# A recurrence fused with a feed-forward block: the linear terms of a step regrouped over VectorE, ScalarE and GpSimd

### What does this kernel compute?

```python
def _derivative(q, p, drive, coupling, bias):
    dq = q - q ** 3 / 3.0 - p + drive + jnp.tanh(q) @ coupling.T + bias
    dp = EPSILON * (q + ALPHA - BETA * p)
    return dq, dp

def _rk4_step(q, p, drive, coupling, bias):      # four derivatives a step
    dq1, dp1 = _derivative(q, p, ...)
    dq2, dp2 = _derivative(q + 0.5 * DT * dq1, p + 0.5 * DT * dp1, ...)
    dq3, dp3 = _derivative(q + 0.5 * DT * dq2, p + 0.5 * DT * dp2, ...)
    dq4, dp4 = _derivative(q + DT * dq3, p + DT * dp3, ...)
    q_next = clip(q + DT / 6.0 * (dq1 + 2 * dq2 + 2 * dq3 + dq4), -20, 20)
    p_next = clip(p + DT / 6.0 * (dp1 + 2 * dp2 + 2 * dp3 + dp4), -20, 20)

# q_trace: q after each of the 256 steps; then, by rows of 512:
h = fwht(q_trace * SU_ug) / 64
h = silu(h @ W_gate.T * (Wscale_gate * 64)) * (h @ W_up.T * (Wscale_up * 64))
h = fwht(h * SU_dp) / 64
out = x + h @ W_down.T * (Wscale_dp * 64)
```

### Which lines change?

ScalarE makes the squares for the cubic, and the factors of the old VectorE products move into constants (`CUBIC`). The linear rest of each stage is written out in the step's own `p`, the drive and the states of the earlier stages: ScalarE makes nine scaled copies a step (four of `p`, three of `r_clip`, two of `r[1]`), apart from the two copies for the next `p` from `r[2]` and `r[3]`; GpSimd adds them, with the drive, in five sums a step and a clamp of `p`, six operations: sums of 3 x 32 columns (stages 0 and 1), 2 x 32 (stage 2) and 32 (stages 2 and 3). Each of GpSimd's stages begins with a wait for VectorE's cubic of that stage. VectorE loses the squares and the two partial sums `r_acc`.

```diff
+CUBIC = [f32(AQ[0] + AQ[0] / A[0]), AQ[1], AQ[2], f32(AQ[3] + 2)]
+R0_TO_1 = f32(AQ[0] / A[1] - E[0] * AQ[0])
...
+P_FACTORS = [-KEEP[0], -KEEP[1], -KEEP[2], 1 + P_SELF]
+R0_FACTORS = [R0_TO_2, R0_TO_3, P_FROM[0] * AQ[0]]
+R1_FACTORS = [R1_TO_3, P_FROM[1] * AQ[1]]
...
 # ScalarE, stage i, behind the four tanh
-                if i < 3:
-                    act.activation(p_drive[:, i, :], src, ACT.Copy,
-                                   scale=c * AQ[i]).then_inc(pdrive_ready[i], 1)
...
-                    act.activation(p_decay[:, i, :], p[:, i, :], ACT.Copy,
-                                   scale=c * BETA).then_inc(pdecay_ready[i], 1)
-                act.activation(p_part[:, i, :], src, ACT.Copy,
-                               scale=P_FROM[i] * AQ[i]).then_inc(ppart_ready[i], 1)
+                act.activation(q_sq[:, i, :], src, ACT.Square,
+                               scale=(AQ[i] / 3) ** 0.5 * AQ[i] / S).then_inc(sq_ready[i], 1)
                 if i == 0:
-                    act.activation(p_part[:, 4, :], p[:, 0, :], ACT.Copy,
-                                   scale=P_SELF).then_inc(pself_ready, 1)
+                    act.wait_ge(p_ready, now)
+                    for f, factor in enumerate(P_FACTORS):
+                        act.activation(p_terms[:, f, :], p[:, :], ACT.Copy,
+                                       scale=factor).then_inc(pterms_ready, 1)
                 if i == 1:
-                    act.wait_ge(push_ready[0], now)
+                    for f, factor in enumerate(R0_FACTORS):
+                        act.activation(r0_terms[:, f, :], r_clip[:, :], ACT.Copy,
+                                       scale=factor).then_inc(r0terms_ready, 1)
+                    act.wait_ge(rest_ready, now)
+                    act.wait_ge(base_ready[0], now)
                     q_high(now, at)
+                if i == 2:
+                    for f, factor in enumerate(R1_FACTORS):
+                        act.activation(r1_terms[:, f, :], r[:, 1, :], ACT.Copy,
+                                       scale=factor).then_inc(r1terms_ready, 1)
+                    act.activation(p_from[:, 0, :], src, ACT.Copy,
+                                   scale=P_FROM[2] * AQ[2]).then_inc(pfrom2_ready, 1)
+                if i == 3:
+                    act.activation(p_from[:, 1, :], src, ACT.Copy,
+                                   scale=P_FROM[3] * AQ[3]).then_inc(pfrom3_ready, 1)
...
 # VectorE, stage i
-                def square():
...
+                def cubic():
+                    dve.wait_ge(sq_ready[i], now)
+                    dve.scalar_tensor_tensor(out=f_slot, in0=q_sq[:, i, :], scalar=CUBIC[i], in1=src,
+                                             op0=ALU.subtract, op1=ALU.mult,
+                                             reverse0=True).then_inc(fq_ready[i], 1)
+                def base():
...
+                    if i == 0:
+                        dve.wait_ge(p_ready, now)
+                        in0, scale, in1 = p[:, :], -1.0, track[:, bass.ds(u_at, SW)]
+                    elif i == 1:
+                        dve.wait_ge(rest_ready, now)
+                        in0, scale, in1 = r_clip[:, :], R0_TO_1, p_terms[:, 0, :]
+                    elif i == 2:
+                        dve.wait_ge(r0rest_ready, now)
+                        in0, scale, in1 = r[:, 1, :], R1_TO_2, r0_rest[:, 0, :]
                     else:
...
+                        dve.wait_ge(r1rest_ready, now)
+                        in0, scale, in1 = r[:, 2, :], R2_TO_3, r1_rest[:, 0, :]
                     dve.scalar_tensor_tensor(out=base_slot, in0=in0, scalar=scale, in1=in1,
...
-                elif i < 3:
-                    square()
-                    t_low(i, 0, now)
-                    rest()
-                    t_low(i, 1, now)
-                    cubic()
-                    if i == 2:
-                        dve.scalar_tensor_tensor(out=r_acc[:, 0, :], in0=r_clip[:, :],
...
+                t_low(i, 0, now)
+                base()
+                t_low(i, 1, now)
+                cubic()
+                if i == 2:
+                    q_low(now, at)
...
 # GpSimd, stage i
+                pool.wait_ge(fq_ready[i], now)
                 if i == 0:
...
+                    pool.wait_ge(pterms_ready, 4 * now)
+                    pool.tensor_tensor(p_terms[:, 0:3, :], p_terms[:, 0:3, :],
+                                       track[:, bass.ds(at, SW)].unsqueeze(1).broadcast_to((P, 3, SW)),
+                                       ALU.add).then_inc(rest_ready, 1)
+                if i == 1:
+                    pool.wait_ge(rest_ready, now)
+                    pool.wait_ge(r0terms_ready, 3 * now)
+                    pool.tensor_tensor(r0_rest[:, :, :], p_terms[:, 1:4, :], r0_terms[:, :, :],
+                                       ALU.add).then_inc(r0rest_ready, 1)
+                if i == 2:
...
+                    pool.tensor_tensor(r1_rest[:, :, :], r0_rest[:, 1:3, :], r1_terms[:, :, :],
+                                       ALU.add).then_inc(r1rest_ready, 1)
+                    pool.wait_ge(pfrom2_ready, now)
+                    pool.wait_ge(r1rest_ready, now)
+                    pool.tensor_tensor(p_acc[:, :], r1_rest[:, 1, :], p_from[:, 0, :],
+                                       ALU.add).then_inc(pacc_ready, 1)
                 if i == 3:
...
+                    pool.wait_ge(pfrom3_ready, now)
+                    pool.wait_ge(pacc_ready, now)
+                    pool.tensor_tensor(p_raw[:, :], p_acc[:, :], p_from[:, 1, :],
                                        ALU.add).then_inc(praw_ready, 1)
                     wait_apart(praw_ready, now)
```

More of the change, by code:

```diff
@@ L55, with f32 @@
 AQ = [A[3], A[0], A[1], A[2]]
-BASE = [float(np.float32(AQ[0] / a)) for a in A[:3]]
-BASE_EXCESS = BASE[0] + 2 * BASE[1] + 2 * BASE[2] - 1
-assert float(np.float32(BASE_EXCESS)) == BASE_EXCESS
+def f32(v):
+    return float(np.float32(v))
+E = [a * EPSILON for a in A[:3]]
+Z = [a * EPSILON * BETA for a in A[:3]]
+KEEP = [1 - Z[0]]
+KEEP += [1 - Z[1] * KEEP[0]]
+KEEP += [1 - Z[2] * KEEP[1]]
+CUBIC = [f32(AQ[0] + AQ[0] / A[0]), AQ[1], AQ[2], f32(AQ[3] + 2)]
+R0_TO_1 = f32(AQ[0] / A[1] - E[0] * AQ[0])
+R0_TO_2 = f32(AQ[0] / A[2] + Z[1] * E[0] * AQ[0])
+R1_TO_2 = -E[1] * AQ[1]
+R1_TO_3 = f32(1 + Z[2] * E[1] * AQ[1])
+R2_TO_3 = f32(2 - E[2] * AQ[2])
+R0_TO_3 = 1 - Z[2] * Z[1] * E[0] * AQ[0] - (
+    (R1_TO_3 - Z[2] * E[1] * AQ[1]) * (CUBIC[0] - AQ[0])
+    + (R2_TO_3 + E[2] * AQ[2]) * (R0_TO_1 + E[0] * AQ[0])
+    + (CUBIC[3] - AQ[3]) * (R0_TO_2 - Z[1] * E[0] * AQ[0]))
+assert abs(f32(R0_TO_3) - R0_TO_3) < 1e-9
+P_FACTORS = [-KEEP[0], -KEEP[1], -KEEP[2], 1 + P_SELF]
+R0_FACTORS = [R0_TO_2, R0_TO_3, P_FROM[0] * AQ[0]]
+R1_FACTORS = [R1_TO_3, P_FROM[1] * AQ[1]]
 BODY_STEPS = 2
@@ L141, in build @@
         q_sq = sb("q_sq", [P, 4, SW])
-        r_acc = sb("r_acc", [P, 2, SW])
-        acc_push = sb("acc_push", [P, SW])
-        p = sb("p", [P, 3, SW])
+        p = sb("p", [P, SW])
         p_raw = sb("p_raw", [P, SW])
[L146 to L151, removed]
+        p_from = sb("p_from", [P, 2, SW])
+        p_acc = sb("p_acc", [P, SW])
+        p_terms = sb("p_terms", [P, 4, SW])
+        r0_terms = sb("r0_terms", [P, 3, SW])
+        r0_rest = sb("r0_rest", [P, 3, SW])
+        r1_terms = sb("r1_terms", [P, 2, SW])
+        r1_rest = sb("r1_rest", [P, 2, SW])
         xh_hi = sb("xh_hi", [P, 2, KT * ROWS], F16)
@@ L215, in build @@
                                        "prod_ready")]
[L217 to L228, removed]
+        sq_ready, fq_ready, base_ready = [
+            sem_set(n, 4) for n in ("sq_ready", "fq_ready", "base_ready")]
+        rclip_ready, p_ready, qhi_ready, qlo_ready = [
+            sem(n) for n in ("rclip_ready", "p_ready", "qhi_ready", "qlo_ready")]
+        pterms_ready, rest_ready, r0terms_ready, r0rest_ready, r1terms_ready, \
+            r1rest_ready, pfrom2_ready, pfrom3_ready, pacc_ready, praw_ready = [
+                sem(n) for n in ("pterms_ready", "rest_ready", "r0terms_ready",
+                                 "r0rest_ready", "r1terms_ready", "r1rest_ready", "pfrom2_ready",
+                                 "pfrom3_ready", "pacc_ready", "praw_ready")]
         had_done, xhi_ready, xlo_ready, y_ready, x_in, out_done = [
@@ L346, in stage @@
                                    scale=AQ[i] / S).then_inc(tfull_ready[i][x], 1)
-                c = A[i] * EPSILON
                 src = r[:, i, :]
@@ L641, in _ @@
             dve.wait_ge(cond_in, 16)
+            dve.wait_ge(drive_set, KT)
             dve.wait_ge(scales_step, 6)
@@ L672, in q_low, with stage @@
                                          op0=ALU.mult, op1=ALU.subtract).then_inc(qlo_ready, 1)
-            def stage(s, now, at, first):
+            def stage(s, now, at, u_at, first):
                 i = s % 4
                 src = r_clip[:, :] if i == 0 else r[:, i, :]
-                def square():
+                def cubic():
```

(52 more changed lines are left out.)

### Where does the old version spend its time?

One profiled execution on the slowest core, in us unless ns is written; L12 is line 12 of the kernel. 1 busy time (PEld: TensorE's weight loads), 2 busy tenths in 40 slices (PEclk: granted clock), 3 DMA queues, 4 the chain that ended last, 5 costly groups with the idle time before them and its releaser, 6 DMA issues.

```text
span 1718.8 us, 98239 instructions
## 1 busy us (share of the span) xinstructions
PE 1532.6 (89%) x36904; PEld 1233.0 (72%) x36904; DVE 1487.3 (87%) x8828; ACT 1046.6 (61%) x7466; POOL 1052.9 (61%) x4105
## 2 busy tenths in 40 slices
PE   0046777899999999999999999999999999999998
PEld 0015666677887877778877787778787777788776
DVE  6988888789988999899989999899989998999942
ACT  2206666566666666666666666666666666666631
POOL 0545666566666666666666666666666666666610
PEclk9995555699999999999999999999999999999999
DMA  8200000000000000000000000000000000000000
GB/s 321 110 0 3 4 4 4 3 4 4 4 4 28 4 4 4 4 29 4 4 4 29 4 4 4 28 4 4 4 4 29 4 4 4 28 5 4 4 26 13
DMA packets 9200, 32.66 MB, mean 19 GB/s; under 512 B 658, under 2 KB 914, under 8 KB 7571
## 3 DMA queue, kind: packets, MB, share of 16 engines
q1 hardware_dynamic: 8722, 26.39, 4.1%
HBM read 22.20 MB, written 4.19 MB: 15 GB/s over the span
## 4 chain that ended last, share of the span: by engine, by line
PE 77%; DVE 3%; issue 1%; ACT 1%; DVEq 0%; POOL 0%; POOLq 0%
PE rec L437 46%; PE ps_up L512 10%; PE ps_y L533 9%; PE ps_gate L512 9%; DVE r L742 1%; PE ps_had L478 1%; PE ps_up L478 1%; ACT t_parts L342 0%; DVE y_sb L784 0%; DVE q_sq L684 0%; DVE t_parts L650 0%; ACT xh_hi L389 0%; DVE hid L768 0%; DVE rec L690 0%; DVE rec L702 0%
## 5 line engine op out<-in xcount | busy, mean ns | idle before, releaser
L342 ACT ACTIVATE t_parts<-r 128x16 f16<-128x16 f32 x2048 | 425.1, 208 | 544.7 <-DVE r L742 480.9
L437 PEld LDWEIGHTS rec<-t_parts,c_lo 128*128 128x128 f16 x16384 | 496.3, 97 | 297.6 <-ACT t_parts L342 271.7
L437 PE MATMUL rec<-t_parts,c_lo 128*128 128x32 f16 x16384 | 586.2, 179 | 76.9 <-ACT t_parts L342 73.3
L437 PE MATMUL rec<-t_parts,c_hi 128*128 128x32 f16 x16384 | 633.8, 179 | 0.9
L437 PEld LDWEIGHTS rec<-t_parts,c_hi 128*128 128x128 f16 x16384 | 526.5, 97 | 22.7
L742 DVE TENSOR_REDUCE r<-rec 128x16 f32<-128x64 f32 x2048 | 424.0, 222 | 106.0 <-PE rec L437 72.0
L870 POOL TENSOR_TENSOR p_move<-p_drive,p_decay 128x32 f32<-128x32 f32 x768 | 220.9, 288 | 322.1 <-ACT p_decay L360 322.1
L345 ACT ACTIVATE t_full<-r 128x16 f32<-128x16 f32 x2048 | 408.3, 199 | 0.0
L650 DVE TENSOR_TENSOR t_parts<-t_full,t_parts 128x16 f16<-128x16 f32 x2048 | 405.8, 198 | 1.6 <-ACT t_full L345 0.2
L873 POOL TENSOR_TENSOR push<-push,p_move 128x32 f32<-128x32 f32 x768 | 194.2, 253 | 60.1
L684 DVE SCALAR_TENSOR_TENSOR q_sq<-r 128x32 f32<-128x32 f32 x768 | 164.5, 214 | 17.6
(11 more groups left out here) (101 smaller groups left out, 2383.2 us busy)
## 6 DMA issues: line engine op xcount, KB each, us to landing
track<-in_w_up SPq DMA_DIRECT2D x1, 4096.0 KB, 15.2
wd_buf<-in_w_gate SPq DMA_DIRECT2D x1, 4096.0 KB, 23.3
raw<-in_w_down SPq DMA_DIRECT2D x1, 4096.0 KB, 27.5
track<-in_x_state SPq DMA_DIRECT2D x1, 4096.0 KB, 12.4
x_res<-in_x_rows SPq DMA_DIRECT2D x8, 512.0 KB, 3.6
out_rows<-y_sb SPq DMA_DIRECT2D x8, 512.0 KB, 2.9
raw<-in_coupling SPq DMA_DIRECT2D x1, 1024.0 KB, 5.6
h<-in_hadamard SPq DMA_DIRECT2D x1, 64.0 KB, 14.8
```

What stands on the lines that cost most here:

```text
L342: act.activation(t_parts[:, i % 2, 2 * x:2 * x + 2, 0, :], half(r[:, i, :], x).rearrange("p (k b) -> p k b", b=B), ACT.Tanh, scale=AQ[i] / ...
L437: done = pe.matmul(wide[h][:, 0:copies, 0:moving, o:o + B], w[:, kt, a * P:(a + 1) * P], src.broadcast_to((P, copies, moving, B)), start=( ...
```

### How fast was the old version?

| | before |
|---|---|
| time, median of 3 runs | 1721.63 us |
| profiled execution: its time | 1720.57 us |
| profiled execution: its span | 1718.8 us |
| TensorE matmul busy | 1532.6 us (89%) |
| VectorE busy | 1487.3 us (87%), 8,828 instructions |
| ScalarE busy | 1046.6 us (61%), 7,466 instructions |
| GpSimd busy | 1052.9 us (61%), 4,105 instructions |
| chain of work that ended last | TensorE 77% of the span, VectorE 3%, ScalarE 1% |
| granted TensorE clock, 100 to 300 us / 800 to 1000 us | 0.57 / 1.00 |

### What was expected?

The recurrence's loop (reduction, tanh, low and high coupling products) was taken to bind; 0.05 us a stage over some 880 full-clock stages takes 44 us off 1721.6 us, giving 1677 us, range 1635 to 1714 us.

### Did it help?

Change in run time: -3.4%.

The kernel after takes 1662.47 us (median of four runs, 1661.28 to 1663.13) against 1721.25 us for the kernel before in the same series: a ratio of 0.966, 95% interval 0.9643 to 0.9677, so 58.8 us less. The forecast was 1677 us, 1635 to 1714 us.

A forecast was written before the change was run, and what follows sets the result against it.

The forecast's parts named there:

- The sum: Recurrence stages at full clock: 0.05 us credited of 0.12 us excess, over some 880 stages, 44 us off 1721.6 us.
- Nothing was counted for the first chunk: First chunk, where TensorE's clock is half: no gain was included in the forecast.
- Much of the excess was put on VectorE: Slow stage: tanh's low half starts behind a partial sum and a square, takes 0.27 us, and holds back the high products.
- Which stages gain: Late low half or partial sum ahead of the reduction: up to 0.1 to 0.15 us; hidden product behind the cubic: little.
- The square on ScalarE was to cost little: ScalarE, where a copy started at 903.65 us: square takes 0.21 us, cubic may start near 903.89 us against 903.91 before.
- GpSimd's work was to move behind the cubic: GpSimd's work moves beside the reduction, from 16 operations a step of 32 columns to six of 32 to 96.
- The forecast's way to the other side: ScalarE and GpSimd handovers add 0.02 us to each of 1,024 stages, nothing freed: 1742 us; chance of slower 0.15.

### Why was the prediction right, and where it had the causes in the wrong order?

**The main cause.** The kernel became faster because GpSimd no longer works beside VectorE while VectorE makes the low halves of tanh, what float16 leaves out of it, that TensorE's products with the high part of the coupling matrix wait for. With VectorE's squares and partial sums all put back in their old order, and only GpSimd's and ScalarE's new handling of the linear terms kept, the kernel took 1673.0 us: 48 of the 58.8 us were still there. With two idle GpSimd sums of 32 columns added to each stage of the kernel after, started when the low halves are made and waited for by nobody, it took 1698.5 us: 36 us were lost again. A low half that started early in a GpSimd sum ended only after it: of 548 in the kernel before that started with at least 0.18 us of a sum to come, 541 ended 0.03 us after it. Between 400 and 1500 us 897 low halves of the kernel before had over 0.08 us of GpSimd work in their first 0.16 us and took 0.221 us; in the kernel after 19 had.

**The sum: a mean stage of 1.47 us against a good one of 1.35 us, with half of the excess credited.** Right, and slightly too low. The forecast took 0.05 us for each of some 880 stages, 44 us. In the seven chunks of 32 steps at the full clock the stages lost 52.5 us, 0.059 us each over 895 spacings; they now take 1.36 to 1.37 us in seven of the eight stages of a body (two steps). Half was a choice between none and all of the excess and not a sum over causes, so that it came so near is in part luck.

**Nothing was counted for the first chunk, where TensorE's clock is half.** This was the mis-sized term: the first chunk went from 187.3 to 181.7 us, so each of its 128 stages lost 0.044 us too. The granted clock was 0.50 between 133 and 320 us, its lower level, before and after. So 52.5 and 5.6 us stand for the forecast's 44 and 0.

**Much of the excess was put on VectorE: the low half of the fourth stage stands behind a partial sum and a square, and takes 0.27 us while GpSimd works.** Both halves of the sentence were in the trace, and the forecast led with the wrong one. The queue ahead of the low half was nearly harmless: in that stage the low half started at 906.44 us, 0.04 us after its tanh had ended (906.20 + 0.20 = 906.40). Its length and that of its neighbours was the harm. All six operations back on VectorE cost 10.5 us; the squares taken off VectorE alone, with GpSimd's old work, made the kernel 44.5 us slower, 1765.5 us, mostly in the fourth stages, where the cubic then waited for ScalarE ahead of the second low half, while GpSimd's sums still met VectorE's operations.

**Which stages gain.** The forecast gave 0.1 to 0.15 us to stages with a late low half or with a partial sum ahead of the reduction, and little to those with the hidden product behind the cubic. The stages with late low halves, both fourth stages and the second step's second, gained 0.133, 0.144 and 0.109 us. The hidden product's gained 0.028 and 0.069 us, little too. But the third stage of the second step, with a partial sum and no hidden product, gained 0.017 us: the partial sum by itself cost little there.

**The square on ScalarE was to cost little, and the cubic to start near its old place.** Right for the new order: the cubic starts 0.69 us after the stage's first tanh before (903.22 to 903.91) and 0.68 us after it in the kernel after (903.46 to 904.14). In the fourth stage of a step the change also moves the cubic behind both low halves; in the old order the square on ScalarE held the second one.

**GpSimd's work was to move behind the cubic.** True, but not by the wait for the cubic. With that wait dropped the kernel took 1661.9 us, as with it; ScalarE's copies, made behind four tanh and a square, release three of the four stages' sums later than the cubic does.

**The forecast's way to the other side**, that the handovers to ScalarE and GpSimd lengthen each stage, didn't come: no wait of VectorE for a GpSimd sum or for ScalarE's square shows among the waits between 400 and 1600 us.

**What stays open.** GpSimd's load gave back 36 us and VectorE's work 10.5 us, measured one at a time; together that leaves some 12 us of the 58.8. The idle sums made 14 operations a step, not 16, and the base of a step's fourth stage waited for a GpSimd sum of that same stage only in the kernel before; that VectorE's work costs more beside a busy GpSimd is possible too. The two loads together were not tried.

The Trainium skill, "SBUF — State Buffer", section "Who interferes with whom", says that a VectorE instruction with two SBUF inputs contends with a GpSimd instruction that reads SBUF, and that one with at most one SBUF input does not, unless it runs in a two-port mode. The trace agrees on who suffers: the low half reads two tiles and took 0.246 us on average beside those 548 sums, while the clamp of the state, which reads one, took 0.184 us in the kernel before, where GpSimd worked beside 179 of 185 sorted ones, and 0.181 us after. In which mode the clamp ran no run here shows. The Trainium skill, the same page, "Summary: rules for kernel authors", says that the second to issue blocks fully until the first has finished. The trace agrees: the 541 low halves ended 0.029 to 0.035 us after the sum beside them. On average a low half beside GpSimd was longer by only 0.05 us (0.221 against 0.167), since many started when their sum was partly done.

### What carries over to other kernels?

Before moving work off a busy engine, sort the lengths of its operations by what the neighbour does at the time, and compare their ends with the ends of the neighbour's. Operations that were a third longer beside GpSimd, and ended just after its sums, named the neighbour here, not the queue, and the cure was to give GpSimd fewer and wider operations and to let them start where VectorE is not making what TensorE waits for. A busy share said little here: VectorE at 85% with GpSimd out of the way was 48 us faster than VectorE at 87% with GpSimd beside it. When an operation moves to another engine, look at what stands behind its consumer in the queue, and where its wait falls to: both cost more here than the operation itself.

### What had not been expected of the hardware

- Two semaphores on one VectorE operation: with the squares made by ScalarE in the kernel before, where the low half had to wait for tanh and for the already reduced state, it started 0.10 us (median) after tanh had ended, against 0.03 us with one wait. With the second wait moved to the linear rest the whole kernel took 24 us less (1765.5 against 1789.5 us).
- A VectorE operation with two SBUF inputs and a GpSimd sum: the low half that started beside a running sum ended 0.03 us after it in 541 of 548 cases (at least 0.18 us of the sum to come): the sum's end, and not its own start, set its end.
- A wider GpSimd sum is cheap: 32 columns took 0.25 us, 64 columns 0.32 us and 96 columns 0.387 us on average, so three sums in one cost about half of three apart. These lines are from the groups of GpSimd between 400 and 1600 us, kernel after:

```profile
L881 POOL TENSOR_TENSOR r_rest<-p_terms,r_terms 128x96 f32<-128x96 f32 x210 | 81.2, 387 | 182.6 <-ACT r_terms L386 172.6 <-DVE rec L712 10.0
...
L886 POOL TENSOR_TENSOR r_rest<-r_rest,r_terms 128x64 f32<-128x64 f32 x210 | 67.0, 319 | 189.3 <-ACT r_terms L393 183.7 <-DVE rec L712 5.5
L890 POOL TENSOR_TENSOR p_acc<-r_rest,p_from 128x32 f32<-128x32 f32 x210 | 53.1, 253 | 30.1
```
